# Eight-core recurrent block: a different order of instructions on GpSimd, ScalarE and VectorE

**Trace summary.** One profiled execution on the slowest core, in us unless ns is written; L12 is line 12 of the kernel. 1 busy time (PEld: TensorE's weight loads), 2 busy tenths in 40 slices (PEclk: granted clock), 3 DMA queues, 4 the chain that ended last, 5 costly groups with the idle time before them and its releaser, 6 DMA issues.

```text
span 116.8 us, 1369 instructions; the slowest of 8 cores (114.5 to 116.8 us)
## 1 busy us (share of the span) xinstructions
PE 98.7 (84%) x360; PEld 56.0 (48%) x360; DVE 96.2 (82%) x234; ACT 81.7 (70%) x138; POOL 49.9 (43%) x77
## 2 busy tenths in 40 slices
PE   3986999999999949494999799909999999998900
PEld 3975455354455333342446488604375464544300
DVE  0358999999469999748599995499999969999981
ACT  4506694777688497985999699999952199924730
POOL 3344758970389898999549199100000000000000
PEclk9999999999999999999999999975599999999997
DMA  2899999950000000000000000000000001300004
GB/s 51 193 339 305 315 212 245 292 183 2 0 0 8 3 0 0 0 0 0 0 0 0 3 6 0 0 0 0 0 0 0 0 0 43 136 0 0 0 10 170
DMA packets 7542, 7.35 MB, mean 63 GB/s; under 512 B 800, under 2 KB 6896, under 8 KB 7536
## 3 DMA queue, kind: packets, MB, share of 16 engines
q1 hardware_dynamic: 7360, 7.24, 21.1%
q10 hardware_dynamic: 176, 0.04, 0.2%
HBM read 6.75 MB, written 0.52 MB: 62 GB/s over the span
## 4 chain that ended last, share of the span: by engine, by line
PE 34%; ACT 24%; POOL 16%; DVE 12%; issue 7%; DMA 4%; SPq 0%; DVEq 0%; POOLq 0%; ACTq 0%
PE ps L1122 9%; ACT weight L526 6%; POOL v_low L431 6%; PE ps L1038 6%; DMA x_all<-x 4%; POOL xn_stage L424 4%; PE ps L1019 4%; POOL rstd L403 4%; ACT v_high L533 3%; DVE weight L751 3%; PE ps L1133 3%; PE ps L1064 3%; ACT weight L491 2%; ACT prev_v L489 2%; PE ps L1032 2%
## 5 line engine op out<-in xcount | busy, mean ns | idle before, releaser
L1064 PE MATMUL ps<-mixed,w_kvr 128*128 128x512 f32 x56 | 25.0, 592 | 0.0
L431 POOL TENSOR_TENSOR v_low<-x_all,v_high 128x1024 fp32r<-128x1024 f32 x7 | 17.7, 2534 | 3.5 <-PE ps L1092 3.1
L686 DVE BATCH_NORM_STATS2 stats<-x_all 128x6 f32<-128x256 f32 x32 | 11.3, 410 | 5.2 <-DMA x_all<-x 5.2
L1064 PEld LDWEIGHTS ps<-mixed,w_kvr 128*128 128x128 f32 x56 | 10.2, 190 | 11.0 <-issue 10.5
L724 DVE SCALAR_TENSOR_TENSOR mixed<-ps,vecs,weight 128x512 f32<-128x512 f32 x14 | 10.4, 741 | 5.0 <-ACT weight L491 5.0
L1090 PE MATMUL ps<-v_high,w_v_low 128*128 128x512 f32 x28 | 14.3, 509 | 0.0
L1019 PE MATMUL ps<-ident,xn_stage 128*128 128x128 f32 x64 | 8.8, 277 | 6.4 <-POOL xn_stage L424 4.8
L1122 PE MATMUL ps<-x_all,w_c 128*128 128x512 f32 x16 | 10.1, 793 | 3.0 <-DVE x_all L774 3.0
L1019 PEld LDWEIGHTS ps<-ident,xn_stage 128*128 128x128 f32 x64 | 6.9, 141 | 11.7 <-issue 9.2
L489 ACT ACTIVATE prev_v<-ps,one_minus 128x512 f32<-128x512 f32 x14 | 9.6, 683 | 2.8 <-PE ps L1019 2.7
L1092 PE MATMUL ps<-v_high,w_v_high 128*128 128x512 f32 x28 | 11.0, 393 | 0.0
(11 more groups left out here) (143 smaller groups left out, 194.3 us busy)
## 6 DMA issues: line engine op xcount, KB each, us to landing
x_all<-x SPq DMA_DIRECT2D x7, 512.0 KB, 10.7
x_all<-x SPq DMA_DIRECT2D x2, 256.0 KB, 4.2
x_all<-x_own_t SPq DMA_DIRECT2D x1, 512.0 KB, 3.3
out<-h SPq DMA_DIRECT2D x2, 256.0 KB, 2.1
w_c<-cn_w SPq DMA_DIRECT2D x1, 256.0 KB, 6.7
w_kvr<-wk_t SPq DMA_DIRECT2D x1, 256.0 KB, 7.6
w_kvr<-wv_t SPq DMA_DIRECT2D x1, 256.0 KB, 8.4
r_tanh<-distance_in SPq DMA_DIRECT2D x1, 256.0 KB, 8.1
```

What stands on the lines that cost most here:

```text
L431: G.tensor_tensor(low_v(n), mixed_v(n), high_v(n).bitcast(F32), ALU.subtract).then_inc(s_vlow, 1)
L686: V.bn_stats(stats[:, n, k, :], raw(n, k)).then_inc(s_stat, 1)
L1064: last = mm(ps[:, k_pair(n) + m, :], w_kvr[:, 0, k, columns], mixed[:, ring(n, 0), k, :], start=(k == 0), stop=(k == M - 1))
```

**Timings so far.**

| what | value |
| --- | --- |
| time, median of 3 runs | 119.53 us (118.79 to 126.27) |
| profiled execution, its own time | 118.69 us |
| its span, slowest core (core 1) | 116.8 us |
| spans of the 8 cores | 114.5 to 116.8 us |
| core 0 | 115.5 us, mean granted TensorE clock 0.995 |
| core 1 | 116.8 us, mean granted TensorE clock 0.964 |
| busy: TensorE / VectorE / ScalarE / GpSimd | 84% / 82% / 70% / 43% |
| chain that ended last | TensorE 34%, ScalarE 24%, GpSimd 16%, VectorE 12% |

**Reference program.**

```python
xn = layernorm(x)
# attention: shift by one token, mix, project, scan over all 4096 tokens
xx = shift_by_one(xn)
k = (xn*mk + xx*(1-mk)) @ Wk.T;  v = (xn*mv + xx*(1-mv)) @ Wv.T;  r = (xn*mr + xx*(1-mr)) @ Wr.T
# step of the scan; w = -exp(time_decay), u = time_first
no = max(o, u+k); A = exp(o-no); B = exp(u+k-no); y = (A*p + B*v) / (A*q + B)
no2 = max(w+o, k); A2 = exp(w+o-no2); B2 = exp(k-no2); p = A2*p + B2*v; q = A2*q + B2; o = no2
s = (sigmoid(r) * y) @ Wo.T
# coupled network, 3 cycles
gf = global_net(mean of xn over tokens)          # two gelu layers, sigmoid
out = xn
for _ in range(3):
    tf = coupling_net(out)                       # three gelu layers, sigmoid
    coupling = 0.1 + range * (0.7*gf + 0.3*tf - 0.5) * 2
    out = out + coupling * twist(out)            # twist swaps halves with signs
x = x + s * silu(out)
```

**Patch.** On GpSimd the normalisations of tiles 5, 6 and 7 each come ahead of the low part that preceded them. On ScalarE the first scan weight comes ahead of the state merge's exponential, and the second ahead of tile 7's exponentials. On VectorE `exponents()`, the input of the scan weights, comes ahead of `weighted_v(1)`; the first coupling (`coupling_first`, `turn(0)`, `update(0)`) comes right behind alpha, ahead of `weighted_v(2)` and `merge_q`; `token_values` and `token_numerator` change places among the scans. No operation is added or taken away.

```diff
--- before.py
+++ after.py
@@ -454,12 +454,12 @@
             G.tensor_tensor(w_v_low[:, :, :], w_kvr[:, 1, :, :], w_v_high[:, :, :].bitcast(F32), ALU.subtract
                             ).then_inc(s_wvlow, 1)
             layer_norm(4)
+            layer_norm(5)
             low_part(1)
-            layer_norm(5)
+            layer_norm(6)
             low_part(2)
-            layer_norm(6)
+            layer_norm(7)
             low_part(3)
-            layer_norm(7)
             low_part(4)
             pool.wait_ge(s_rscale, M)
             G.tensor_tensor(d_own, d_own, xt_own[:, :, 0:TN], ALU.add).then_inc(s_radd, 1)
@@ -537,6 +537,13 @@
                 for m in range(M):
                     act.wait_ge(done, m + 1)
                     S.copy(kv[:, w, m, :], ps[:, pair + m, :]).then_inc(s_kv, 1)
+
+            def scan_weights(i, kind, sign, start):
+                for m in range(M):
+                    S.activation(ex[kind][:, m, :], rel[:, m, :], ACT.Relu, scale=sign, bias=start[:, m:m + 1]
+                                 ).then_inc(s_relu, 1)
+                act.wait_ge(s_relu, M * (i + 1))
+                S.activation(ex[kind], ex[kind], ACT.Exp, scale=-1.0).then_inc(s_ex, 1)
 
             def global_act(i):
                 act.wait_ge(s_gp, i + 1)
@@ -622,20 +629,16 @@
             S.preload_act_table_set(EXP_LN_SET)
             exponentials(5)
             exponentials(6)
-            exponentials(7)
-            act.wait_ge(s_merge, 4)
-            S.activation(cand_exp[:, :, :], cand_rel[:, :, :], ACT.Exp).then_inc(s_mexp, 1)
             act.wait_ge(s_const, 6)
             act.wait_ge(s_negdecay, 1)
             act.wait_ge(s_rel, 1)
-            for i, (kind, sign, start) in enumerate((
-                    (STATE_W, -1.0, decay_pos), (TOKEN_W, 1.0, decay),
-                    (STATE_Y, -1.0, vecs[:, FIRST:FIRST + M]), (TOKEN_Y, 1.0, neg_first))):
-                for m in range(M):
-                    S.activation(ex[kind][:, m, :], rel[:, m, :], ACT.Relu, scale=sign, bias=start[:, m:m + 1]
-                                 ).then_inc(s_relu, 1)
-                act.wait_ge(s_relu, M * (i + 1))
-                S.activation(ex[kind], ex[kind], ACT.Exp, scale=-1.0).then_inc(s_ex, 1)
+            scan_weights(0, STATE_W, -1.0, decay_pos)
+            act.wait_ge(s_merge, 4)
+            S.activation(cand_exp[:, :, :], cand_rel[:, :, :], ACT.Exp).then_inc(s_mexp, 1)
+            scan_weights(1, TOKEN_W, 1.0, decay)
+            exponentials(7)
+            scan_weights(2, STATE_Y, -1.0, vecs[:, FIRST:FIRST + M])
+            scan_weights(3, TOKEN_Y, 1.0, neg_first)
 
             S.preload_act_table(ACT.Gelu)
             gelu1(1)
@@ -942,6 +945,7 @@
             scan_starts()
             merge_states()
             scan_o()
+            exponents()
             weighted_v(1)
             dve.wait_ge(s_ga, 3)
             dve.wait_ge(s_const, 6)
@@ -949,24 +953,21 @@
             dve.wait_ge(s_alpha, 1)
             V.scalar_tensor_tensor(out=alpha[:, :], in0=alpha[:, :], scalar=0.7, in1=base_sign[:, :],
                                    op0=ALU.mult, op1=ALU.add).then_inc(s_alpha, 1)
-            exponents()
-            weighted_v(2, (0,))
-            merge_q()
             dve.wait_ge(s_alpha, 2)
             coupling_first()
             turn(0)
-            weighted_v(2, (1,))
-            weighted_v(3, (0,))
             update(0)
-            weighted_v(3, (1,))
+            weighted_v(2)
+            weighted_v(3)
             scan_p_weight()
             weighted_v(4, (0,))
+            token_values()
+            weighted_v(4, (1,))
+            merge_q()
             scan_q()
-            weighted_v(4, (1,))
-            token_numerator()
-            token_values()
             weighted_v(5, (0,))
             scan_p()
+            token_numerator()
             weighted_v(5, (1,))
             denominator()
             turn(1)
```

**Effect.** Faster: a run takes 1.2% less time than it did.

The ratio of the changed kernel's time to that of the kernel before is 0.9878, with a 95% interval of 0.9846 to 0.991: it is 1.2% faster, which on 119.53 us is 1.46 us (0.9878 x 119.53 = 118.07 us). Over all 22 executions of each the medians are 119.06 us and 119.87 us. In the profiled execution after, cores 0 and 2 had one more low spell of TensorE's clock (0.63 and 0.64 from 12 to 16 us, 1.00 on the other six), so I read core 7 of after beside core 7 of before.

The account below looks back on a forecast made before the run. It took GpSimd's chain up to 55 us, then ScalarE and Gelu ahead of layer 2, as the bound. Between gains of 3.7 us (clock held) and 0.9 us (clock low) it took 2.5: 119.5 - 2.5 = 117.0 us, range 115.0 to 118.9.

Parts of the forecast that it names:

- The prediction's sum: First half, GpSimd: one low part (2.37 us) fewer and a filled 0.3 us wait bring tile 7's transposes 2.4 to 2.8 us earlier.
- The loss: Layers 2 and 3 of cycle 1: a low clock spell of about 5.7 us at half speed takes back up to 2.8 us.
- The term that was mis-sized: Layer 2 of cycle 1, at 87.15 us before, was to start some 3.7 us earlier, with Gelu ending near 83.5 us.
- The likeliest case: Whole kernel: a gain of 2.5 us, from 119.5 to 117.0 us.
- one case with the clock held: TensorE under layers 2 and 3: the clock does not fall, and the gain at the end is 3.7 us.
- the low case: TensorE under layers 2 and 3: the clock falls after the idle stretch, and the gain at the end is 0.9 us.
- The coupled state: Second half, VectorE: the state is ready some 7 us earlier, so layer 1 starts as the v projections end, near 73 us.
- ScalarE's pauses: ScalarE from tile 7's transposes on: claimed to have no pause, so it moves 2.4 to 2.8 us earlier with them.

**Why the prediction was right in direction and range, and which terms were off.**

- **Main cause.** The time fell by only 1.2% because two effects largely cancelled: GpSimd's order brought about 2.8 us, and ScalarE's and VectorE's orders took 2.05 us of it back by putting a low clock under layer 2 of cycle 1. The gain is GpSimd's: with the normalisation of tiles 5, 6 and 7 ahead of the low parts, tile 7's transposes and all of ScalarE's chain behind them came 2.8 us earlier. The prediction's sum had 2.4 to 2.8 us. With this order alone the kernel took 0.9832 of the time before (interval 0.976 to 0.9904) on one chip, and its undisturbed cores (mean clock above 0.93) took 113.15 us against 116.15 us on another.
- **What took most of it back.** The prediction said that layer 1 of cycle 1 would start early, that layer 2 would still wait for ScalarE's Gelu, that TensorE would idle about 5 us in between, and that the clock would then be low under layer 2. All of that is in the trace: 4.31 us idle, granted clock 0.52 and 0.62 in the next two windows of 4 us, layer 2 at 3.78 us instead of 1.98 on core 7. The loss was forecast as up to 2.8 us and was 2.05 us in the mean of cores 4 to 7 (1.4 to 2.8 us), read from layer 2's start to ScalarE's last step of the cycle, the factor. Filling the pause with 36 transposes whose result nobody reads brought layer 2 back to 1.98 us and the way from its start to the factor from 9.92 to 7.16 us, so it is the clock that cost this.
- **The term that was mis-sized.** Layer 2 was to start 3.7 us earlier; it started 2.8 us earlier. The 0.9 us between them came from the slowest core before, core 1, where the slow layer 1 ended late and pushed three steps of a v projection in front of layer 2 (87.15 us, 0.92 us behind Gelu's end). On core 1 itself this was won: layer 2 came at 83.01 us after, 4.1 us earlier, 0.55 us of it an earlier start of the core. But on the seven other cores layer 2 had started within 0.1 us of Gelu's end already, so there was no such wait to win. A step read off the slowest core was taken for a step of every core.
- **The size.** The likeliest case was 2.5 us, between one case with the clock held (3.7 us) and one with it low (0.9 us); that charged 1.2 us for the clock. But no core of the profiled execution held its clock: all eight idled over 4 us there, and the price was 2.05 us in the mean of four. Measured were 1.46 us (ratio 0.9878), nearer to the low case, and inside the range (118.07 us against 115.0 to 118.9 us). The prediction gave "faster by over 2%" a slightly larger chance than "within 2%"; it was within 2%.
- **The coupled state.** The state that layer 1 waits for was to be ready 7 us earlier, before the v projections end. It came 5.5 us earlier (73.04 against 78.54 us on core 7), and layer 1 still waited 0.49 us for it. That cost nothing, since layer 2 waited for Gelu.
- **ScalarE's pauses.** ScalarE was said to have no pause behind tile 7's transposes. It had two, of 0.37 and 1.00 us on core 1, waiting for the global network on TensorE; they kept their length in the kernel after and shifted with the rest, so the 2.8 us passed through.
- **VectorE's and ScalarE's orders.** From the removal of the 3 us wait for the coupled state the prediction expected only the 0.9 us above, and then took the clock's price off. The runs show a price and no gain: without the GpSimd order the two orders made undisturbed cores 2.3 us slower (118.45 against 116.15 us), and with the clock held by filler work the whole change reached 113.1 us, the same as GpSimd's order alone (113.15 us). It is VectorE's order that moves the pause: with ScalarE's put back into the changed kernel, the pause was still 4.35 us and layer 2 took 3.53 us.
- The Trainium skill, "TensorE: Matmul & The Clock Gate", section "What's actually happening", says that the clock has two levels, 1.2 and 2.4 GHz, and that the recent busyness of the engine picks one. The traces agree: on core 7 the windows behind a pause show 0.52 to 0.62, the others 1.00. The Trainium skill, "ScalarE: Activation LUTs", section "What ACT_TABLE_LOAD costs", gives about 1283 ns for a table load; the trace has 1.28 us, before and after, and it is this load, behind the last scan weight, that holds layer 2.

The times show less of the clock's price than the cores do. On the chip where both were run, the GpSimd order alone was 1.35 us faster than the whole change by the medians of the times, while the way from layer 2 to the factor was 2.2 us shorter in the mean of the eight profiled cores. None of that was given back behind the factor: from there to the end of the span it took 23.6 and 23.7 us in the mean. The time counts the slowest core alone, and with the GpSimd order alone that was a core already late at tile 7's transposes (core 3, at 54.53 us; the others at 52.12 to 53.31 us). What stays open is why single cores are late there, and what a filled pause would bring in device time where no core is disturbed.

**What to carry to other kernels.**

Before an engine is fed earlier, find what its next step but one waits for: if that doesn't move, the pause only changes its place, and a pause of TensorE brings a low clock along that falls on whatever runs next. Look under which work the low spell lies: here it was harmless under layer 1, whose result waited anyway, and cost 2 us under layer 2. Where such a pause cannot be closed, cheap TensorE work in it is worth trying, with a length that also fits a core at a lower clock: here 36 transposes took 4.09 us on core 7 but 4.90 us on a core with a mean clock of 0.83, where they held layer 2 up by 1.87 us. And a wait seen only on the slowest core should be looked for on the others before it is counted.

**What the runs showed of the hardware.**

- A pause of 3.0 us of TensorE ahead of layer 1 lowered the clock on seven of eight cores of the kernel before. Core 0 held it (mean 0.995) and yet spanned 115.5 us, amid the others (114.5 to 116.8 us): the same low spell is free or costly by what lies under it.
- With pauses of about 4.3 us ahead of layer 2 the loss differed from core to core in one execution of the changed kernel (8.55 to 10.14 us from layer 2's start to the factor, against 7.06 to 7.16 us before), with the same instructions.
- Thirty-six 128 x 128 transposes of the identity in that pause, 4.09 us in all, kept the granted clock at 1.00 on core 7 through the stretch where it had been 0.52 to 0.62, and layer 2 took 1.98 or 1.99 us on all six undisturbed cores of that execution.
